# Probabilities normalised wholly on GpSimd, with a new order of the loop on every engine

### Which function is being tuned?

```python
def attn_layer(x, Wqkv, qs, ksc, Wo):        # 16 heads of 64, window 32
    q, k, v = split(x @ Wqkv)
    q = l2norm(q) * qs
    k = l2norm(k) * ksc
    q = q * cos * scale + rotate_half(q) * sin * scale
    k = k * cos * inv + rotate_half(k) * sin * inv
    # each window of 32 queries sees its own 32 keys and the 32 before
    attn = softmax(where(mask, -max, q @ k.T * 8.0))
    return (attn @ v) @ Wo

def ffn_layer(x, g, bln, W1, b1, W2, b2):
    xn = (x - mu) / sqrt(var + 1e-05) * g + bln
    a, gate = split(xn @ W1 + b1)
    return a * gelu(gate) @ W2 + b2

for i in range(6):
    x = attn_layer(shift_tokens(x), ...) + x
    x = ffn_layer(shift_tokens(x), ...) + x
```

### What does the change do?

All four halves of a pair's probabilities are normalised on GpSimd. The order of operations in the loop body is another one on GpSimd, ScalarE, VectorE and TensorE, with other PSUM slots for several of them; TensorE's body now reaches two pairs ahead in place of three, GpSimd's three in place of four. SyncE moves the rows of x2 between the two shifts of v. The waits that order the engines follow the new sequence (`turned_x`, `copy_v`, `sums`, `scores`, `USES`). Nothing that is computed changes. In the diff most of the removed lines of the bodies of ScalarE, VectorE and TensorE are cut, as the old bodies stand above; lines with `+` and lines with a blank give the new order.

```diff
@@ SyncE
                 def shifts(p):
                     shift_v(p, 0)
+                    shift_x2(p - 1)
                     shift_v(p, 1)
-                    shift_x2(p - 1)
...
@@ GpSimd
                                    op=ALU.mult).then_inc(tab_ready, BT)
                 def body(i):
+                    if on(i + 1):
+                        add(i + 1, 1, 1)
                     if on(i):
                         variance(i)
+                    if on(i + 1):
+                        weights(i + 1, 0, 0)
+                    if on(i):
                         deviation(i)
                     if on(i + 1):
+                        weights(i + 1, 0, 1)
+                    if on(i):
+                        add_bias(i)
+                    if on(i + 2):
+                        table(i + 2)
+                    if on(i + 3):
+                        gather(i + 3)
+                    if on(i + 2):
+                        add(i + 2, 0, 0)
+                        add(i + 2, 0, 1)
+                    if on(i + 1):
                         weights(i + 1, 1, 0)
+                        weights(i + 1, 1, 1)
                     if on(i + 2):
                         norms(i + 2, 0, 1)
+                        norms(i + 2, 0, 0)
                         norms(i + 2, 1, 0)
                         add(i + 2, 1, 0)
                         norms(i + 2, 1, 1)
-                        add(i + 2, 1, 1)
-                    if on(i + 4):
-                        gather(i + 4)
-                    if on(i + 2):
-                        weights(i + 2, 0, 0)
-                    if on(i + 3):
-                        add(i + 3, 0, 0)
-                        add(i + 3, 0, 1)
-                    if on(i + 4):
-                        table(i + 4)
-                    if on(i + 3):
-                        norms(i + 3, 0, 0)
-                    if on(i + 1):
-                        add_bias(i + 1)
-                steps(pool, 4, body)
+                steps(pool, 3, body)
             @block.scalar
@@ ScalarE
+                    after(act, v_done, 2 * p)
                     act.wait_ge(xs_edge, p + 1)
                     act.wait_ge(xT_done, p + 1)
-                    after(act, pv_done, n - 1)
+                    if b == 0:
+                        after(act, pv_done, n - 1)
                     after(act, vs_ready, 16 * VS_DMAS * n)
                     act.activation(V[:, b, :, :].rearrange("p e (h d) -> p e h d", h=HP),
+                    if on(i + 2):
+                        copy_v(i + 2, 0, slot[2])
+                    if on(i + 1):
+                        attended(i + 1, 0, slot[3])
+                    if on(i):
+                        affine(i, slot[1])
+                    if on(i + 2):
+                        square_q(i + 2, 1, slot[0])
+                    act.preload_act_table(ACT.Gelu)
+                    if on(i + 1):
+                        turned_p(i + 1, 1, slot[3])
                     if on(i + 3):
                         x_edge(i + 3)
...
+                    if on(i + 2):
+                        square_k(i + 2, 1, slot[2])
+                    if on(i):
+                        gated(i, slot[0])
+                    if on(i + 1):
+                        attended(i + 1, 1, slot[3])
+                    if on(i + 2):
+                        turned_k(i + 2, 0, slot[1])
+                        k_edge(i + 2, 0)
+                        turned_q(i + 2, 0, slot[3])
+                        k_edge(i + 2, 1)
+                    act.preload_act_table(ACT.Exp)
                     if on(i + 3):
                         turned_x(i + 3, slot[3])
...
                     if on(i + 2):
                         expo(i + 2, 0, 0)
+                        turned_q(i + 2, 1, slot[1])
+                        copy_v(i + 2, 1, slot[0])
                         expo(i + 2, 0, 1)
...
+                    if on(i + 1):
+                        x2_last(i + 1)
+                    if on(i + 2):
+                        turned_k(i + 2, 1, slot[0])
                     if on(i + 3):
...
+                        square_k(i + 3, 0, slot[1])
                         square_q(i + 3, 0, slot[2])
                     if on(i + 2):
                         turned_p(i + 2, 0, slot[3])
                     if on(i + 1):
...
+                        centred(i + 1)
                     if on(i + 2):
                         expo(i + 2, 1, 0)
...
                         expo(i + 2, 1, 1)
...
                 steps(act, 3, body)
@@ VectorE
                     h = slice(HEADS * which, HEADS * which + HEADS)
-                    if b == 0 and which == 0:
+                    if ((1, 0), (0, 1))[which][b]:
                         dve.wait_ge((sq_q, sq_k)[which], n + 1)
                     dve.tensor_reduce(ss[:, b, h, 0], squares[:, which, :].rearrange("p (h d) -> p h d", d=HD),
...
+                    if on(i + 1):
+                        row_max(i + 1, 1, 0, slot[0])
+                        row_max(i + 1, 1, 1, slot[0])
+                        less_max(i + 1, 1, 0, slot[0])
+                        less_max(i + 1, 1, 1, slot[0])
+                    if on(i + 2):
+                        rope_sin(i + 2, 0, 1, slot[1])
+                        sums(i + 2, 0, 0)
+                    if on(i + 1):
+                        totals(i + 1, 1, 0)
+                        totals(i + 1, 1, 1)
+                        inverse(i + 1, 1, 0)
+                        inverse(i + 1, 1, 1)
+                    if on(i + 2):
+                        sums(i + 2, 0, 1)
+                        floor(i + 2, 0, 0)
+                        floor(i + 2, 0, 1)
+                        rope_cos(i + 2, 1, 0, slot[0])
+                        rope_sin(i + 2, 1, 0, slot[0])
+                    if on(i + 1):
+                        add_x(i + 1, 0, slot[1])
+                    if on(i + 2):
+                        sums(i + 2, 1, 0)
+                        normed(i + 2, 0, 1)
+                        floor(i + 2, 1, 0)
                         sums(i + 2, 1, 1)
+                        normed(i + 2, 0, 0)
+                        rope_cos(i + 2, 1, 1, slot[2])
+                    if on(i):
+                        product(i, slot[0])
+                    if on(i + 2):
+                        rope_sin(i + 2, 1, 1, slot[2])
                         floor(i + 2, 1, 1)
+                    if on(i + 1):
+                        add_x(i + 1, 1, slot[1])
+                        statistics(i + 1, 0)
+                    if on(i + 2):
                         normed(i + 2, 1, 0)
...
                     if on(i):
...
+                        residual(i, slot[3])
+                    if on(i + 2):
+                        row_max(i + 2, 0, 0, slot[2])
+                        row_max(i + 2, 0, 1, slot[2])
+                        less_max(i + 2, 0, 0, slot[2])
+                        less_max(i + 2, 0, 1, slot[2])
+                    if on(i + 1):
+                        statistics(i + 1, 1)
+                        moments(i + 1)
+                    if on(i + 2):
+                        totals(i + 2, 0, 0)
                         normed(i + 2, 1, 1)
...
                         inverse(i + 2, 0, 0)
...
                     if on(i + 3):
                         rope_cos(i + 3, 0, 0, slot[2])
                     if on(i + 2):
-                        weights(i + 2, 0, 1)
+                        totals(i + 2, 0, 1)
+                        inverse(i + 2, 0, 1)
                     if on(i + 3):
                         rope_sin(i + 3, 0, 0, slot[2])
...
-                        weights(i + 2, 1, 1)
...
+                        rope_cos(i + 3, 0, 1, slot[1])
                 steps(dve, 3, body)
@@ TensorE
                 USES = (
-                    ((ropeq, 2, 2, 2), (qbd_ready, 2, 1, 2), (kT_ready, 2, 1, 2), (gl_ready, 1, 1, 0), (ropek, 2, 1, 3)),
-                    ((S_read[1], 2, 2, 1), (ropek, 2, 2, 2), (S_read[1], 2, 1, 2), (x2_ready, 2, 2, 1), (qbd_ready, 2, 2, 2)),
-                    ((v_copied, 2, 1, 2), (xnT_ready, 1, 1, 0), (PT_ready, 2, 2, 1), (oT_ready, 2, 2, 1), (sq_q, 2, 1, 3)),
-                    ((PT_ready, 2, 1, 1), (oT_ready, 2, 1, 1), (x2_ready, 2, 1, 1), (v_copied, 2, 2, 2), (xsT_ready, 1, 1, 3), (hT_ready, 1, 1, 0), (kT_ready, 2, 2, 2), (x_new, 1, PAIRS + 1, 0)),
+                    ((v_copied, 2, 2, 1), (kT_ready, 2, 2, 1), (S_read[1], 2, 2, 1), (ropeq, 2, 2, 2), (gl_ready, 1, 1, 0), (hT_ready, 1, 1, 0)),
+                    ((qbd_ready, 2, 2, 1), (ropek, 2, 1, 2), (xnT_ready, 1, 1, 0), (x2_ready, 2, 1, 1), (kT_ready, 2, 1, 2), (x2_ready, 2, 2, 1)),
+                    ((sq_q, 2, 1, 2), (v_copied, 2, 1, 2), (ropek, 2, 2, 2), (S_read[1], 2, 1, 2)),
+                    ((xsT_ready, 1, 1, 2), (PT_ready, 2, 1, 1), (oT_ready, 2, 1, 1), (PT_ready, 2, 2, 1), (oT_ready, 2, 2, 1), (qbd_ready, 2, 1, 2), (x_new, 1, PAIRS + 1, 0)),
                 )
```

(202 more changed lines are left out.)

8 lines of the change are left out of this document (removed).

### What does the profiler show before the change?

The page is one execution under the profiler, slowest core; times in us unless marked ns, Lnnn a source line. Parts: engine busy times, 40 slices in busy tenths (PEclk is TensorE's granted clock), DMA queues, the critical chain, the costliest instruction groups (busy, mean ns, idle before and its releaser), DMA issues. The chain is left out here.

```text
span 1865.5 us, 77485 instructions
## 1 busy us (share of the span) xinstructions
PE 1705.1 (91%) x32320; PEld 1257.1 (67%) x32320; DVE 1585.5 (85%) x2633; ACT 1244.1 (67%) x1900; POOL 1322.4 (71%) x845
## 2 busy tenths in 40 slices
PE   2666678999999999999999999999999999999985
PEld 1555446767777777777777777777777777777764
DVE  3455588989999999999999999999999999999982
ACT  2564546667676777767677776767677676767763
POOL 2111177788787878878787887878788787878860
PEclk9698989999999999999999999999999999999996
DMA  4000012212122221222222121222222122221211
GB/s 130 1 1 1 1 35 68 67 46 71 43 68 71 58 59 49 65 65 58 64 58 59 53 78 49 58 64 52 68 56 70 50 58 66 62 53 37 65 41 47
DMA packets 90279, 101.08 MB, mean 54 GB/s; under 512 B 33394, under 2 KB 48368, under 8 KB 89968
## 3 DMA queue, kind: packets, MB, share of 16 engines
q1 hardware_dynamic: 90224, 100.29, 20.5%
HBM read 20.54 MB, written 1.05 MB: 12 GB/s over the span
## 5 line engine op out<-in xcount | busy, mean ns | idle before, releaser
L928 POOL TENSOR_TENSOR rnorm<-ssm,minus_half 128x16 f32<-128x16 f32 x192 | 601.5, 3140 | 8.1 <-DVE ssm L1220 8.1
L1430 PE MATMUL slot<-wqkv,xsT 128*128 (+1 forms) x1152 | 573.3, 608 | 22.3 <-DVE x L1278 15.9
L921 POOL TENSOR_TENSOR qk<-qk,qk_sin 128x1024 f32<-128x1024 f32 x192 | 453.2, 2361 | 127.0 <-DVE qk_sin L1203 127.0
L1430 PEld LDWEIGHTS slot<-wqkv,xsT 128*128 128x128 f32 x1152 | 194.8, 192 | 139.5 <-issue 103.5
L1229 DVE TENSOR_TENSOR qk<-qk,rnorm 128x1024 f32<-128x1024 f32 x192 | 236.9, 1234 | 35.6 <-POOL qk L921 21.8
L1195 DVE TENSOR_TENSOR qk<-slot,rot_l 128x1024 f32<-128x1024 f32 x192 | 234.0, 1219 | 23.0 <-PE slot L1430 11.3
L1203 DVE TENSOR_TENSOR qk_sin<-slot,rot_l 128x1024 f32<-128x1024 f32 x192 | 233.1, 1214 | 0.0
L1213 DVE TENSOR_REDUCE ss<-squares 128x16 f32<-128x1024 f32 x192 | 227.9, 1187 | 0.0
L1486 PEld LDWEIGHTS slot<-PT,Vw 64*64 64x64 f32 x9216 | 191.3, 136 | 48.8 <-issue 48.8
L1498 PEld LDWEIGHTS slot<-wo,oT 128*128 128x128 f32 x1536 | 188.0, 193 | 46.9 <-issue 39.1
L1081 ACT ACTIVATE PT<-slot 128x1024 f32<-128x1024 f32 x96 | 98.1, 1022 | 175.5 <-PE slot L1466 175.5
(11 more groups left out here) (140 smaller groups left out, 3236.8 us busy)
## 6 DMA issues: line engine op xcount, KB each, us to landing
Vw<-V SPq DMA_DIRECT2D x384, 128.0 KB, 2.3
Vw<-V SPq DMA_DIRECT2D x384, 64.0 KB, 2.0
wqkv<-in_L_ffn_Wqkv SPq DMA_DIRECT2D x30, 256.0 KB
wo<-in_L_ffn_Wo SPq DMA_DIRECT2D x24, 128.0 KB
xs<-x SPq DMA_DIRECT2D x48, 56.0 KB
qk<-in_L_attn_x SPq DMA_DIRECT2D x4, 512.0 KB, 4.3
w<-in_L_ffn_W SPq DMA_DIRECT2D x6, 341.0 KB, 3.0
wqkv<-in_L_ffn_Wqkv SPq DMA_DIRECT2D x1, 1536.0 KB
```

What stands on the lines that cost most here:

```text
L921: pool.tensor_tensor(out=qk[:, b, which, :], in0=qk[:, b, which, :], in1=qk_sin[:, which, :], op=ALU.add).then_inc((uq_done, uk_done)[whic ...
L928: pool.tensor_tensor(out=rnorm[:, b, h], in0=ssm[:, b, h], in1=minus_half[:, h], op=ALU.pow).then_inc((rq_done, rk_done)[which], 1)
L1430: mm = pe.matmul(at[:, BANK * h:BANK * h + BANK], xsT[:, b * P:(b + 1) * P], w, start=True, stop=True)
```

### How long did it take before?

| | |
|---|---|
| time, median of three runs | 1867.25 us (1863.71 to 1871.95) |
| profiled execution | 1867.34 us |
| span of the profile | 1865.5 us |
| busy: TensorE matmul | 1705.1 us (91%) |
| busy: TensorE weight load | 1257.1 us (67%) |
| busy: VectorE | 1585.5 us (85%) |
| busy: GpSimd | 1322.4 us (71%) |
| busy: ScalarE | 1244.1 us (67%) |

### What was predicted before the run?

The prediction took TensorE to set the loop's pace, busy 395.8 of 400 us. From 1867 us it took 18 us, 15 for waits won back by the order and 3 for shorter ends, giving 1849 us, range 1820 to 1890.

### What happened to the run time?

New time over old: 1.0437, so slower.

The changed kernel takes 1949.81 us in the median of four runs (1946.43 to 1952.96), against 1868.96 us before. The ratio is 1.0437, with a 95% interval of 1.0409 to 1.0465: 4.4% slower, some 81 us. The profiled execution has a span of 1944.4 us.

The account below looks back on a forecast made before the run.

Parts of the forecast that it names:

- the thin ends of the loop: TensorE busy 17.0 of 20 us at the loop's fill, 15.9 at its drain; shorter look-ahead worth perhaps 3 us.
- 15 us of TensorE's waits: TensorE in the loop: the new order was expected to win back half of an estimated 30 us loss.
- The three handovers that were named: TensorE's weight loads wait 8.1 us for query copy, 7.0 for residual sum, 2.9 for affine; the new order breaks these.
- The handover that the prediction feared: Second tile's probabilities, weighed after only one half of the widening, 1.4 us; the new order makes this handover close.
- The loss to be won back: TensorE's waits over the loop: true loss put at 30 us, between 16 (idle matmuls) and 67 (weight-load waits).
- the move itself: Two multiplies a pair go from VectorE to GpSimd; neither passes TensorE, so worth nothing directly.
- The rival named for a slower result: GpSimd's four serial 3.1 us powers plus two multiplies outlast TensorE's 33 us; 0.6 us a pair, 1896 us; slower 0.25.

Follow-up runs that it names:

- the last run: Changed kernel with both loads moved, scores opening TensorE's body and ScalarE's copy of the shifted rows cut by tiles: 1865.17 us, ratio 0.9986 to the kernel before.

### Why was the prediction wrong?

The prediction was 1849 us with a range to 1890 us; the kernel took 1949.81 us. The main cause is SyncE's queue at each layer's start, where one load stalls it and another is issued too late. The sum had no term for it, and with both loads moved the kernel was 52.3 us faster. The second is that the new order costs TensorE time in every pair where a gain was forecast.

- **Missed: SyncE's queue at the layer boundaries, about 52 us of the 81.** The change also lets SyncE load w1, the first feed-forward weights, behind the first pair of a layer in place of the second (`if p == 2 - 1:` became `if p == 1 - 1:`, which the diff ahead does not show). This load waits for the last narrowing of the old layer (the matmuls that end its feed-forward part), and SyncE stood there 20.0 us, against 1.7 us before, with the shifts of the next pair behind it; TensorE then waited 3.2 us for keys. The output weights, loaded behind the first pair's shifts, came 3.0 us too late for the projection: in the new order TensorE reached it 6.5 us after SyncE began to issue them, before the change 11.6 us after. Behind the two holes TensorE ran at a granted clock of 0.69 and 0.57. With the load of w1 alone put back the kernel took 1922.57 us, with the output weights issued ahead of the shifts too 1897.48 us: 27.2 and 25.1 us less. The prediction spoke of the thin ends of the loop and read a stretch of the kernel before, in which the layer boundaries do not stand out; that stretch shows nothing of what a changed queue does at them five times in the run.
- **Wrong in sign: the order was to return 15 us of TensorE's waits.** The three handovers that were named (waits for the query copy, the residual sum and the affine) did vanish, but a pair went from 32.65 to 33.42 us, and with the boundaries mended the kernel still took 30 us more than before the change. Two new waits took more than the old gave back. TensorE's body now ends with the scores, and TensorE stood idle 0.45 us at each jump back to the body's start; with the scores put at the head of the body, in the same sequence, 21.0 us came back (1876.45 us). And ScalarE's copy of the shifted rows waits for values that TensorE makes right ahead of it, so TensorE stood 0.36 us a pair for it; with that copy cut by tiles the kernel took 1865.17 us, another 11.3 us less. The handover that the prediction feared, probabilities turned 1.4 us ahead of their use, does not appear among TensorE's waits in the stretch that was read.
- **The size of what could be won was too large.** The loss to be won back was put at 30 us, between the 16 us that idle matmuls showed and the 67 us of waiting weight loads. With all four faults mended, the two at the boundaries and the two in each pair, the weight loads' waits for other engines are down from 18.0 to 2.9 us in 400, TensorE's matmuls are busy 398.2 of 400 us, and the pair still takes 32.66 us, as before. Most of the waiting of weight loads behind running matmuls was therefore not time to be won; the idle time of the matmuls, 4.2 us in 400 before the change, was the nearer guide.
- **Half right: the move itself.** That it costs nothing by itself agrees with the last run, which has all four multiplies on GpSimd and the same time per pair as before. The busy times were forecast at 358 us in 400 for VectorE and 354 for GpSimd. In the last run, at the old pace, VectorE is busy 365.3 us: 9.1 us came off, not 16.5. The 357.3 us that it showed with only the boundaries mended is near the forecast by luck, as fewer pairs fit into the stretch there. GpSimd is busy 341.9 us, not 354: a power that took 3.15 us takes 2.91 us in the new order. With two halves put back on VectorE in the new order, each behind its reciprocal, the kernel was 62 us slower (1959.15 against 1897.48 us), and TensorE waited up to 1.1 us a pair for VectorE; other places for them were not tried.
- **The rival named for a slower result was not the cause.** It was GpSimd's powers closing a loop with VectorE, at 1896 us. GpSimd has the same work in the last run, where the pair takes 32.66 us: its work did not hold the pair at 33.4 us.

What stays open: with hardly a wait left on TensorE the new order is no faster per pair than the old, which had 4.2 us of idle matmuls in 400. The 128 score matmuls of a tile are busy 1.56 to 1.64 us in the last run and 1.48 to 1.49 us before, in steady pairs. That is about 0.23 us more a pair, near the 0.2 us a pair that the shorter idle time gives back; why they take longer was not tested. The 3 us forecast for shorter ends of the loop is not settled either: the last run is 1.9 us shorter than the kernel before, which lies within the noise.

### What carries over to other kernels?

A reordered loop is not costed by its steady state alone: for every in-order queue, look at what a moved blocking wait holds back at the rare events, here a weight load at each layer's start that stood 20 us ahead of small copies. On the engine that sets the pace, look for idle time at the loop's jump and try the jump at another place (here behind 12 narrow matmuls in place of 128 short ones, worth 21.0 us), and keep work between a producer and the consumer of its copied result. Take the idle time of matmuls, not the waits of weight loads, as the first guide to what an order can win, and look whether the new order makes the busy time itself longer.

### What was not expected of the hardware?

- The same jump on TensorE cost 0.45 us a pair behind 128 short score matmuls and nothing visible behind 12 narrow ones, in the new order and in the kernel before. The Trainium skill ("Advanced Engine Details and Errata", Control Flow Timing) states about 108 ns for a compare-and-branch; the gap here is four times that, and no run here shows what else is in it.
- VectorE and GpSimd held each other up when both multiplied or added from SBUF: with two multiplies put back on VectorE in the new order, one took 1.50 us in place of 0.69 us on VectorE and an addition 1.24 us in place of 0.73 us on GpSimd, whichever came second. The Trainium skill ("SBUF — State Buffer", SBUF: two separate sides) calls the pair of ports that they share an exclusive lock, taken for a whole instruction by the one that starts first, also against a VectorE operation with two SBUF inputs where GpSimd reads SBUF; the trace agrees, as the later operation ended only after the earlier one, 0.5 to 0.6 us behind it both times. The kernel before kept the two apart: its multiply on VectorE took 0.69 us throughout the stretch that was read.
